# Delta heads of a two-layer decoder: the triangular solve applies L squared three times and L to the fourth is not formed

## The chip, the cores and the metric

The kernel runs on one core of one Trainium2 chip. The metric is the device time of one execution in microseconds (us); the time before is 2554.12 us, the median of three runs (2553.01 to 2554.63). A second execution was recorded by the hardware profiler; all rows below are from that one.

The engines are named as in the profile: PE multiplies matrices (PEld loads its weights), ACT, DVE and POOL work on whole tiles, SP issues the DMAs. PE writes into PSUM banks of 128x512 values, and ACT or DVE must copy a bank out before PE can use the result or write the bank again.

## The reference

The model is a decoder of two layers. The change touches the first part of it alone, the gated delta rule of layer 0, with 16 key heads and 2 value heads for each. For one value head and one chunk of tokens the reference computes (cut):

```python
M = where(tri_s, einsum('bhnci,bhndi->bhncd', k_b, k) * decay, 0.0)       # strictly lower triangular
Tinv = solve_triangular(eye + M, broadcast_to(eye, M.shape), lower=True)
u = Tinv @ v_b
w = Tinv @ (k_b * exp(g)[..., None])
attn_loc = where(tri, einsum('bhnci,bhndi->bhncd', q, k) * decay, 0.0)
def step(S, inp):
    v_new = u_i - w_i @ S
    o_i = qg_i @ S + a_i @ v_new
    S = S * exp(gl_i)[..., None, None] + einsum('bhck,bhcv->bhkv', kd_i, v_new)
```

The result is multiplied by silu(z), normalised, and projected by `W_out`. Five more stages follow, none of them touched.

## The kernel before

`delta_heads` runs over the 16 key heads. A head works on 4 batches, `NC` = 2 chunks of 128 tokens and `VR` = 2 value heads; g = 2c + a (`NG` = 4 of them) counts the pairs of chunk c and value head a. One tile of 128x512 holds the four 128x128 matrices of one g, one for each batch. So the helper `four` is always four matmuls of 128x128 into one PSUM bank.

**The inverse.** I + M is split into its diagonal 16x16 blocks and the rest, C. DVE inverts the diagonal blocks (they go through DRAM and back, which gives `TdT`), and L = Td C is what is left. L is zero from its eighth power on, so the inverse applied to a vector y is (I - L)(I + L²)(I + L⁴) Td y. For this PE forms, in two pairs of g, the matrices `LT` and `L` (negated, in `nLT` and `nL`), then `L2T` and `L2`, then `L4T`: five `four`s for each g, 20 in a head. ACT copies each one out (`empty`). I call this stretch the *formation*; it begins when `TdT` has landed.

**The solve.** `solve(s, c)` has four steps: `TdT` times the values, then `L4T`, `L2T` and `nLT` times the running `Y`, each one accumulated in the bank `ybank[a]` on top of what stands there. A step is one `four` for a = 0 and one for a = 1; ACT copies `ybank[a]` to `Y[a]` (`y_copy`) while PE works on the other a. The solve runs once for each chunk, with the matmuls `O`, `S0`, `KS` and `QS` (the state and the output) between the two.

**The order** on each engine is written out by hand. For one head PE runs: the products of keys and queries (`KK`, `KQ`, `VT`), six fills of projections for the next head, the output stage of the previous head (`end`), two more fills and four fills of z; then the formation, `F_SS` (32 short matmuls of one column that sum the squares of the next head's k and q), solve 0, `O`, `S0`, `KS`, `QS`, solve 1, `O` again and `F_KT`. `F_SS` waits for POOL's four squares (`sq_done`), which wait for ACT's silu of k and q (`silu_done`), which wait for DVE's convolutions (`conv_done`). In ACT's order silu of q stands after the copies of the first pair of g, silu of the first v after those of the second pair.

**Banks.** The ring `work` has four PSUM banks, given out by a running use number (`W_USES` = 46 a head); `wait_free` and `wait_emptied` are PE's waits for a copy out. The first bank of the solve, `ybank`, stands apart from it.

Of the kernel before, what the change touches and what calls it, by code (L numbers as in the profile page):

```python
# [18 lines left out]
P = 128  # L19
B, T, DIM = 4, 256, 256  # L20
# [229 lines left out]
VR = HV // HK  # L250
# [122 lines left out]
def delta_heads(nc, K):  # L373
# [16 lines left out]
    NG = NC * VR  # L390
    W_USES, F_USES, Y_USES = 46, 14, 8

    KK, KQ, VT, TAIL, LP = 0, 2, 4, 8, 16
    names, u = {}, LP
    for pair in range(2):
        for kind in ("LT", "L"):
            for j in range(2):
                names[kind, 2 * pair + j] = u + 2 * j + (kind == "L")
        u += 4
        for kind in ("L2T", "L2"):  # L400
            for j in range(2):
                names[kind, 2 * pair + j] = u + 2 * j + (kind == "L2")
        u += 4
        for j in range(2):
            names["L4T", 2 * pair + j] = u + j
        u += 2
    O0, S0, KS, QS, O1 = u, u + 2, u + 4, u + 6, u + 8
    O_USE = [O0, O0 + 1, O1, O1 + 1]
    assert O1 + 2 == W_USES
    OT, YO = 0, 4  # L410
    with ExitStack() as ctx:
# [40 lines left out]
        L2T = [t.sb(f"L2T{g}", [P, B * P]) for g in range(NG)]  # L452
        L4T = [t.sb(f"L4T{g}", [P, B * P]) for g in range(NG)]
        nL = [t.sb(f"nL{j}", [P, B * P]) for j in range(2)]
        L2 = [t.sb(f"L2{j}", [P, B * P]) for j in range(2)]
        junk = t.sb("junk", [P, P])
        KKm, KQm, X, Y = KX[0:2], KX[2:4], KX[0:2], KX[2:4]
        usil, ufac, ogT, oS, S = nLT, L2T, L4T, nL, L2
        sq = [M[0:2], M[2:4]]
# [110 lines left out]
        def _(pe):  # L570
# [81 lines left out]

            def solve(s, c, extra):
                for e, mats in enumerate((TdT, L4T, L2T, nLT)):
                    for a in range(VR):
                        g = 2 * c + a
                        y_step(s, a, 4 * c + e, mats[g], vpp[g] if e == 0 else Y[a])
                    if extra:
                        extra.pop(0)()

# [5 lines left out]
            def body(s, more, prev):  # L666
# [25 lines left out]
                for pair in range(2):  # L692
# [4 lines left out]
                    for g in gs:  # L697
                        work.wait_emptied(pe, s, names["LT", g])
                        work.wait_emptied(pe, s, names["L", g])
                        four(s, names["L2T", g], lambda b: unit(nL[g % 2], b), lambda b: unit(nLT[g], b))  # L700
                        four(s, names["L2", g], lambda b: unit(nLT[g], b), lambda b: unit(nL[g % 2], b))
                    for g in gs:
                        work.wait_emptied(pe, s, names["L2T", g])
                        work.wait_emptied(pe, s, names["L2", g])
                        four(s, names["L4T", g], lambda b: unit(L2[g % 2], b), lambda b: unit(L2T[g], b))
                if more:
                    fill(nxt, F_SS)
                for g in (2, 3):
                    work.wait_emptied(pe, s, names["L4T", g])

                solve(s, 0, [])
                for a in range(VR):
# [15 lines left out]
                for a in range(VR):  # L728
                    work.wait_emptied(pe, s, KS + a)
                solve(s, 1, [])  # L730
                for a in range(VR):
# [9 lines left out]
        def _(act):  # L741
# [43 lines left out]
            def solve(s, c):  # L785
                for e in range(4):
                    for a in range(VR):
                        y_copy(s, a, 4 * c + e, Y[a] if e < 3 else X[a])
# [25 lines left out]
            def body(s, more, prev):  # L814
# [15 lines left out]
                for pair in range(2):  # L830
# [4 lines left out]
                    for g in gs:  # L835
                        empty(s, names["L2T", g], L2T[g])
                        empty(s, names["L2", g], L2[g % 2])
                    for g in gs:
                        empty(s, names["L4T", g], L4T[g])
                    if more:  # L840
# [1776 lines left out]
```

## Time and profile before

| what | value |
|---|---|
| median of three runs | 2554.12 us (2553.01 to 2554.63) |
| the profiled execution | 2558.52 us, its span (first to last instruction) 2556.2 us |
| PE busy | 2280.7 us, 89% of the span |
| DVE, ACT, POOL busy | 1560.2, 1338.1, 636.1 us |
| mean granted PE clock | 0.947 of full speed |
| the stage of the delta heads | from 77 us to about 1525 us |

The profiled execution is 4.4 us above the median. A matmul of f32 operands shows as two records, so a `four` is 8 records and a step of the solve 16. "idle before" is time in which the engine did nothing before a row, with what ended it; "issue" there means that no cause shows.

### The profile page before, as it was taken

The numbers are of one execution on the slowest core, as the hardware profiler recorded it, in microseconds if no ns is written. First come the engines' busy times: TensorE is split into PE (matmuls) and PEld (weight loads), VectorE is DVE, ScalarE is ACT, GpSimd is POOL, SyncE is SP. The second block draws the span as 40 slices with busy tenths as digits, with TensorE's granted clock in tenths as the row PEclk, the third lists the DMA queues.
The fourth block names the chain that finished last, engine by engine and source line by source line (L and its number), as shares of the span: only waits on it lengthen the run. The fifth ranks groups of instructions, "written<-read, shape, count | busy, mean of one in ns | idle before, by whom it ended". The sixth has DMA issues, their size and how long they took to land. (4 is left out here: it accounts for less than half of the span.)

```text
span 2556.2 us, 41404 instructions
## 1 busy us (share of the span) xinstructions
PE 2280.7 (89%) x14516; PEld 1921.2 (75%) x14516; DVE 1560.2 (61%) x2819; ACT 1338.1 (52%) x3209; POOL 636.1 (25%) x393
## 2 busy tenths in 40 slices
PE   4799999999999998998999886799979998899978
PEld 2588778778877877877887875588756664799966
DVE  5756775775685576576568524655456666655553
ACT  4365655565665565655656552233235553566642
POOL 0332341442343234144234301000033442100010
PEclk9799999999999999999999897799989998899988
DMA  2101101111210110120120000211011000000010
GB/s 99 51 22 54 42 24 53 48 26 45 58 42 23 55 42 23 54 58 10 51 58 17 5 9 11 65 48 48 7 29 30 26 19 30 1 0 0 0 36 17
DMA packets 144870, 85.45 MB, mean 33 GB/s; under 512 B 85492, under 2 KB 123382, under 8 KB 144696
## 3 DMA queue, kind: packets, MB, share of 16 engines
q1 hardware_dynamic: 144696, 83.23, 11.5%
q8 instruction: 97, 1.59, 0.3%
q14 instruction: 77, 0.63, 0.1%
HBM read 77.82 MB, written 5.37 MB: 33 GB/s over the span
## 5 line engine op out<-in xcount | busy, mean ns | idle before, releaser
L750 ACT ACTIVATE d_padded<-d_f 64x256 f32<-64x256 f32 x512 | 193.8, 379 | 243.2 <-PE d_f L587 232.3
L783 ACT ACTIVATE d_KX<-d_y 128x512 f32<-128x512 f32 x256 | 152.9, 597 | 154.2 <-PE d_y L649 154.2
L1116 POOL TENSOR_TENSOR d_fb<-d_fb,k_minus_half 128x8 f32<-128x8 f32 x32 | 53.7, 1677 | 482.4 <-DVE d_fb L975 482.4
L2177 ACT ACTIVATE y_e<-y_s,y_nmax 128x256 f32<-128x256 f32 x256 | 119.0, 470 | 101.9 <-DVE y_nmax L2251 101.9
L2251 DVE TENSOR_REDUCE y_nmax<-y_s 128x2 f32<-128x512 f32 x128 | 88.6, 692 | 108.8 <-PE y_s L1181 108.8
L611 PE MATMUL d_f<-a_w_z,k_xnT 128*128 128x256 f32 x512 | 120.9, 391 | 17.3 <-ACT d_z L763 12.7
L2097 PEld LDWEIGHTS y_o<-y_v,y_pT 128*128 128x128 f32 x1024 | 125.6, 193 | 14.0 <-issue 12.9
L611 PEld LDWEIGHTS d_f<-a_w_z,k_xnT 128*128 128x128 f32 x512 | 96.6, 193 | 47.8 <-ACT d_z L763 18.4
L2097 PE MATMUL y_o<-y_v,y_pT 128*128 (+1 forms) x1024 | 129.8, 253 | 1.4 <-ACT y_pT L2188 1.3
L1134 POOL TENSOR_TENSOR d_at<-d_E,d_KX 128x512 f32<-128x512 f32 x64 | 121.6, 1930 | 4.9 <-DVE d_KX L1002 4.9
L1032 DVE TENSOR_TENSOR d_prod<-d_inv,d_prob 128x1 f32<-128x1 f32 (+14 forms) x240 | 113.4, 472 | 11.2 <-DMA d_prob<-scr_d 3.5
L633 PE MATMUL d_w<-d_w_out,d_L4T 128*128 128x256 f32 x512 | 117.1, 388 | 1.6 <-ACT d_L4T L811 0.6
L892 DVE TENSOR_SCALAR d_ss<-d_f 128x16 f32<-128x16 f32 x16 | 2.8, 175 | 189.1 <-PE d_f L595 189.1
L587 PE MATMUL d_f<-a_w_v,d_quarters 128*128 128x512 f32 x256 | 116.9, 600 | 0.0
L633 PEld LDWEIGHTS d_w<-d_w_out,d_L4T 128*128 128x128 f32 x512 | 98.3, 195 | 17.5 <-issue 3.5
L1100 POOL TENSOR_TENSOR d_M<-d_kT 128x512 f32<-128x512 f32 x32 | 51.5, 1629 | 194.6 <-ACT d_kT L758 194.6
L1053 DVE TENSOR_TENSOR d_nLT<-d_w,d_z 128x512 f32<-128x512 f32 x32 | 22.1, 692 | 123.4 <-PE d_w L642 123.0
L1123 POOL TENSOR_TENSOR d_L2T<-d_nLT,d_fo 128x512 f32<-128x512 f32 x64 | 92.6, 1467 | 5.8 <-DVE d_fo L980 5.8
L1139 POOL TENSOR_TENSOR d_C<-d_M,k_off_blocks 128x512 f32<-128x512 f32 x64 | 93.1, 1483 | 2.5 <-DVE d_M L1013 2.5
L1179 PE MATMUL y_s<-y_khl,y_qm 128*128 128x256 f32 x256 | 83.2, 325 | 10.8 <-DVE y_s L1163 10.8
L587 PEld LDWEIGHTS d_f<-a_w_v,d_quarters 128*128 128x128 f32 x256 | 45.7, 189 | 61.7 <-issue 37.3
L798 ACT ACTIVATE d_junk<-d_nLT 128x128 f32<-128x128 f32 x256 | 79.0, 308 | 17.9 <-DVE d_nLT L1078 4.7
(425 smaller groups left out, 6477.9 us busy)
## 6 DMA issues: line engine op xcount, KB each, us to landing
d_g_row<-g_rows SPq DMA_DIRECT2D x32, 512.0 KB, 4.5
a_w_k<-W_qkvz SPq DMA_DIRECT2D x16, 512.0 KB, 5.0
a_w_q<-W_qkvz SPq DMA_DIRECT2D x16, 512.0 KB, 5.9
a_w_v<-W_qkvz SPq DMA_DIRECT2D x16, 512.0 KB, 6.9
a_w_z<-W_qkvz SPq DMA_DIRECT2D x16, 256.0 KB, 3.4
d_w_out<-W_out SPq DMA_DIRECT2D x16, 256.0 KB, 2.9
f_w<-W1T SPq DMA_DIRECT2D x22, 128.0 KB, 2.2
f_w<-W3T SPq DMA_DIRECT2D x22, 128.0 KB, 2.3
```

The source lines that it names most:

```text
L587: last = pe.matmul(bank[:, :], own, w_in[min(j, 2)][:, k, :], start=(k == 0), stop=(k == KC - 1))
L611: last = pe.matmul(front.bank(s, f)[:, i * 256:(i + 1) * 256], xnT[:, k, columns(2 * j + i)], w_in[3][:, k, :], start=(k == 0), stop=(k == ...
L633: last = pe.matmul(work.bank(s, base + YO + j)[:, i * 256:(i + 1) * 256], unit(ogT[2 * c + a], b), w_out[:, a, :], start=(a == 0), stop=(a ...
L750: last = act.activation(padded[j % NCB][64 * half:64 * (half + 1), 2 * (f % 2) + i, TAPS - 1:], front.bank(s, f)[64 * i:64 * (i + 1), half ...
L783: act.activation(out[:, :], ybank[a][:, :], ACT.Copy).then_inc(y_read[a], 1)
L1032: ch.link(dve.tensor_tensor(prod[:, 0:i, 0:i], inv[:, 0:i, 0:i], broadcast(prob[:, i, 0:i], 1, i), ALU.mult))
L1123: pool.tensor_tensor(tile4(ufac[g]), tile4(usil[g]), col4(fo[:, g % 2, :], g // 2), ALU.mult).then_inc(uf_ready, 1)
L1134: pool.tensor_tensor(at[g][:, :], E[g][:, :], KQm[c][:, :], ALU.mult).then_inc(at_ready, 1)
L1139: pool.tensor_tensor(tile4(C[g]), tile4(M[g]), over(K["off_blocks"]), ALU.mult).then_inc(c_ready, 1)
L2097: last = pe.matmul(mixed.bank(s, 0)[:, m * XHD:(m + 1) * XHD], pT[b][:, (2 * ck + c) * P:(2 * ck + c + 1) * P], v[:, ck * B + b, bass.ds(h ...
L2177: last = act.activation(e[p][:, m, :], scored.bank(s, b)[:, c * T:(c + 1) * T], ACT.Exp, bias=nmax[p][:, 2 * b + c:2 * b + c + 1], accum_o ...
L2251: dve.tensor_reduce(nmax[s.parity][:, 2 * b:2 * b + 2], scored.bank(s, b)[:, :].rearrange("p (c k) -> p c k", c=NC), AX_X, ALU.max, negate ...
```

## The change

- `L2` and `L4T` are not formed: 3 `four`s for each g in place of 5, 12 in a head in place of 20, with 8 copies by ACT fewer.
- The solve has five steps. After y0 = Td v, `squared_once` computes L² y0 into banks of the ring (uses `D0`, `D1`), ACT copies them to `first_order`, and then L² is applied to `first_order` (which adds L⁴ y0 to the bank), L² to `Y`, and L to `Y`. That is one `four` and one copy more for each g, 4 in a head.
- `W_USES` falls from 46 to 42, so banks of the ring are given out at other numbers. Two tiles get other names (`ogT`, `carried`).
- The title of the change speaks of six fills ahead of the output stage. These stand in both kernels: the diff has no line on them.

```diff
-    W_USES, F_USES, Y_USES = 46, 14, 8
+    W_USES, F_USES, Y_USES = 42, 14, 8
...
-    O0, S0, KS, QS, O1 = u, u + 2, u + 4, u + 6, u + 8
+    D0, O0, S0, KS, QS, D1, O1 = (u + 2 * i for i in range(7))
+    D_USE = [D0, D1]
...
+        first_order = ogT[0:VR]
...
-            def solve(s, c, extra):
-                for e, mats in enumerate((TdT, L4T, L2T, nLT)):
-                    for a in range(VR):
-                        g = 2 * c + a
-                        y_step(s, a, 4 * c + e, mats[g], vpp[g] if e == 0 else Y[a])
+            def squared_once(s, c, a):
+
+                pe.wait_ge(y_read[a], s.count(Y_USES, 4 * c + 2))
+                four(s, D_USE[c] + a, lambda b: unit(L2T[2 * c + a], b), lambda b: unit(Y[a], b))
+
+            def solve(s, c):
+                for a in range(VR):
+                    y_step(s, a, 4 * c, TdT[2 * c + a], vpp[2 * c + a])
+                for a in range(VR):
+                    squared_once(s, c, a)
+                for a in range(VR):
+                    work.wait_emptied(pe, s, D_USE[c] + a)
+                    y_step(s, a, 4 * c + 1, L2T[2 * c + a], first_order[a])
+                for a in range(VR):
+                    y_step(s, a, 4 * c + 2, L2T[2 * c + a], Y[a])
+                for a in range(VR):
+                    y_step(s, a, 4 * c + 3, nLT[2 * c + a], Y[a])
...
                         four(s, names["L2T", g], lambda b: unit(nL[g % 2], b), lambda b: unit(nLT[g], b))
-                        four(s, names["L2", g], lambda b: unit(nLT[g], b), lambda b: unit(nL[g % 2], b))
-                    for g in gs:
-                        work.wait_emptied(pe, s, names["L2T", g])
-                        work.wait_emptied(pe, s, names["L2", g])
-                        four(s, names["L4T", g], lambda b: unit(L2[g % 2], b), lambda b: unit(L2T[g], b))
                 if more:
                     fill(nxt, F_SS)
                 for g in (2, 3):
-                    work.wait_emptied(pe, s, names["L4T", g])
-
-                solve(s, 0, [])
+                    work.wait_emptied(pe, s, names["L2T", g])
+
+                solve(s, 0)
...
             def solve(s, c):
-                for e in range(4):
+                for a in range(VR):
+                    y_copy(s, a, 4 * c, Y[a])
+                for a in range(VR):
+                    empty(s, D_USE[c] + a, first_order[a])
+                for e in range(1, 4):
                     for a in range(VR):
                         y_copy(s, a, 4 * c + e, Y[a] if e < 3 else X[a])
...
                     for g in gs:
                         empty(s, names["L2T", g], L2T[g])
-                        empty(s, names["L2", g], L2[g % 2])
-                    for g in gs:
-                        empty(s, names["L4T", g], L4T[g])
                     if more:
                         silu(nxt, 1 + pair)
```

PE, the formation's second pair of g and what follows it, before (`w0` to `w3` are the banks of the ring, the digits behind the other names are buffers; `d_L20` is `L2` number 0):

```order
L642 MATMUL d_w2<-d_TdT,d_C2 128x128 x4
L642 MATMUL d_w3<-d_C2,d_TdT 128x128 x4
L642 MATMUL d_w0<-d_TdT,d_C3 128x128 x4
L642 MATMUL d_w1<-d_C3,d_TdT 128x128 x4
L642 MATMUL d_w2<-d_nLT2,d_nL0 128x128 x4
L642 MATMUL d_w3<-d_nL0,d_nLT2 128x128 x4
L642 MATMUL d_w0<-d_nLT3,d_nL1 128x128 x4
L642 MATMUL d_w1<-d_nL1,d_nLT3 128x128 x4
L642 MATMUL d_w2<-d_L2T2,d_L20 128x128 x4
L642 MATMUL d_w3<-d_L2T3,d_L21 128x128 x4
L595 MATMUL d_f0<-k_ones,d_M 128x1 x16
```

The same place in the changed kernel:

```order
L640 MATMUL d_w2<-d_TdT,d_C2 128x128 x4
L640 MATMUL d_w3<-d_C2,d_TdT 128x128 x4
L640 MATMUL d_w0<-d_TdT,d_C3 128x128 x4
L640 MATMUL d_w1<-d_C3,d_TdT 128x128 x4
L640 MATMUL d_w2<-d_nLT2,d_nL0 128x128 x4
L640 MATMUL d_w3<-d_nLT3,d_nL1 128x128 x4
L593 MATMUL d_f0<-k_ones,d_M 128x1 x16
```

Four of ten `four`s are gone, and `F_SS` (into `d_f0`) comes behind six of them.

PE, solve 0, before (`d_y0` and `d_y1` are the banks `ybank`, `d_KX2` and `d_KX3` the two `Y`):

```order
L649 MATMUL d_y0<-d_vpp0,d_TdT 128x128 x4
L649 MATMUL d_y1<-d_vpp1,d_TdT 128x128 x4
L649 MATMUL d_y0<-d_KX2,d_L4T0 128x128 x4
L649 MATMUL d_y1<-d_KX3,d_L4T1 128x128 x4
L649 MATMUL d_y0<-d_KX2,d_L2T0 128x128 x4
L649 MATMUL d_y1<-d_KX3,d_L2T1 128x128 x4
L649 MATMUL d_y0<-d_KX2,d_nLT0 128x128 x4
L649 MATMUL d_y1<-d_KX3,d_nLT1 128x128 x4
```

The same place in the changed kernel:

```order
L647 MATMUL d_y0<-d_vpp0,d_TdT 128x128 x4
L647 MATMUL d_y1<-d_vpp1,d_TdT 128x128 x4
L640 MATMUL d_w0<-d_KX2,d_L2T0 128x128 x4
L640 MATMUL d_w1<-d_KX3,d_L2T1 128x128 x4
L647 MATMUL d_y0<-d_ogT0,d_L2T0 128x128 x4
L647 MATMUL d_y1<-d_ogT1,d_L2T1 128x128 x4
L647 MATMUL d_y0<-d_KX2,d_L2T0 128x128 x4
L647 MATMUL d_y1<-d_KX3,d_L2T1 128x128 x4
L647 MATMUL d_y0<-d_KX2,d_nLT0 128x128 x4
L647 MATMUL d_y1<-d_KX3,d_nLT1 128x128 x4
```

One step more, in two banks of the ring; the two a still alternate in every step.

## Rows read from the trace of the kernel before

**Rows 1.** The page, part 1, first line: busy time, share of span, instructions.

```profile
PE 2280.7 (89%) x14516; PEld 1921.2 (75%) x14516; DVE 1560.2 (61%) x2819; ACT 1338.1 (52%) x3209; POOL 636.1 (25%) x393
```

**Rows 2.** Stretch KK to LT: busy PE, PEld, DVE, ACT, POOL; clock, DMA.

```profile
441.69:483.55 41.86, 37.90 (x161) 26.26 (x161) 37.25 (x74) 22.12 (x58) 22.82 (x13) 0.96 0.09 15
```

**Rows 3.** Groups by line, PE, delta heads: records | busy, mean ns | idle before.

```profile
L642 PE MATMUL d_w<-d_TdT,d_C 128*128 128x128 f32 x512 | 71.1, 283 | 14.0 <-DMA d_TdT<-scr_t 14.0
...
L642 PE MATMUL d_w<-d_L2T,d_L 128*128 128x128 f32 x512 | 64.8, 280 | 0.0
```

**Rows 4.** Timeline of PE, one head, formation to O: start, length, what, records.

```profile
483.55 1.15 PE L642 MATMUL d_w<-d_TdT,d_C 128*128 128x128 f32 x8 [0.49 <-DMA d_TdT<-scr_t]
484.54 1.06 PE L642 MATMUL d_w<-d_C,d_TdT 128*128 128x128 f32 x8
...
490.79 2.03 PE L642 MATMUL d_w<-d_L2T,d_L 128*128 128x128 f32 x16
492.65 1.06 PE L642 MATMUL d_w<-d_TdT,d_C 128*128 128x128 f32 x8
...
501.66 3.63 PE L595 MATMUL d_f<-k_ones,d_M 128*128 128x1 f32 x32
505.15 3.30 PE L649 MATMUL d_y<-d_vpp,d_TdT 128*128 128x128 f32 x16
508.24 2.36 PE L649 MATMUL d_y<-d_KX,d_L4T 128*128 128x128 f32 x16
510.44 2.01 PE L649 MATMUL d_y<-d_KX,d_L2T 128*128 128x128 f32 x16
512.28 2.01 PE L649 MATMUL d_y<-d_KX,d_nLT 128*128 128x128 f32 x16
515.03 2.02 PE L642 MATMUL d_w<-d_KX,d_at 128*128 128x128 f32 x16 [0.73 <-issue]
```

**Rows 5.** Busy time by stretch, LT to F_SS: second and last of 15 heads.

```profile
210.47:228.59 18.12, 18.12 (x160) 18.12 (x161) 10.13 (x9) 12.36 (x21) 2.04 (x2) 1.00 0.36 117
...
1395.37:1413.49 18.12, 18.12 (x161) 18.12 (x161) 10.14 (x9) 12.35 (x21) 2.04 (x2) 1.00 0.10 30
```

**Rows 6.** Busy time by stretch, F_SS to the solve's third step: three heads, sum.

```profile
407.16:417.56 10.40, 10.40 (x66) 10.40 (x65) 5.13 (x9) 3.33 (x5) 2.90 (x1) 0.67 0.18 47
501.66:510.44 8.78, 8.78 (x67) 8.78 (x65) 5.02 (x9) 3.33 (x5) 2.90 (x1) 0.81 0.13 28
...
684.70:691.91 7.21, 7.21 (x67) 7.21 (x65) 3.45 (x7) 3.33 (x5) 2.90 (x1) 1.00 0.01 2
...
sum 135.19, PE 135.19 PEld 135.19 DVE 71.99 ACT 49.99 POOL 43.96; mean PE 9.01 PEld 9.01 DVE 4.80 ACT 3.33 POOL 2.93
```

**Rows 7.** Timeline of PE, another head, between the solves: S0, then KS.

```profile
424.01 1.95 PE L642 MATMUL d_w<-d_KX,d_kd 128*128 128x128 f32 x16
425.79 2.01 PE L642 MATMUL d_w<-d_L,d_kT 128*128 128x128 f32 x16
```

**Rows 8.** Timeline of ACT, head of rows 4: last copy of pair 0, silu.

```profile
492.85 0.60 ACT L779 ACTIVATE d_L4T<-d_w 128x512 f32<-128x512 f32 x1 [0.37 <-PE d_w L642]
493.35 1.05 ACT L758 ACTIVATE d_qT<-d_qT 128x1024 f32<-128x1024 f32 x1
```

**Rows 9.** Timeline of POOL, the same head: the squares of k and of q.

```profile
478.74 3.42 POOL L1100 TENSOR_TENSOR d_M<-d_kT 128x512 f32<-128x512 f32 x2 [9.54 <-ACT d_kT L758]
494.47 2.04 POOL L1100 TENSOR_TENSOR d_M<-d_qT 128x512 f32<-128x512 f32 x2 [12.32 <-ACT d_qT L758]
```

**Rows 10.** Timeline of DVE, the same head: convolutions, and the first row after.

```profile
479.31 3.92 DVE L875 SCALAR_TENSOR_TENSOR d_qT<-d_padded,d_tap,d_qT 128x1024 f32<-128x1024 f32 x2
...
483.27 1.29 DVE L877 SCALAR_TENSOR_TENSOR d_qT<-d_padded,d_tap,d_qT 128x1024 f32<-128x1024 f32 x1
...
505.33 0.17 DVE L892 TENSOR_SCALAR d_ss<-d_f 128x16 f32<-128x16 f32 x1 [11.52 <-PE d_f L595]
```

**Rows 11.** Timeline of PE, last head: the solve's first step.

```profile
1501.18 2.02 PE L649 MATMUL d_y<-d_vpp,d_TdT 128*128 128x128 f32 x16 [0.73 <-issue]
```

More of the change, by code:

```diff
@@ L399, in delta_heads @@
         u += 4
[L400 to L403, printed above, removed]
         for j in range(2):
-            names["L4T", 2 * pair + j] = u + j
+            names["L2T", 2 * pair + j] = u + j
         u += 2
-    O0, S0, KS, QS, O1 = u, u + 2, u + 4, u + 6, u + 8
+    D0, O0, S0, KS, QS, D1, O1 = (u + 2 * i for i in range(7))
+    D_USE = [D0, D1]
     O_USE = [O0, O0 + 1, O1, O1 + 1]
@@ L452, in delta_heads @@
         L2T = [t.sb(f"L2T{g}", [P, B * P]) for g in range(NG)]
-        L4T = [t.sb(f"L4T{g}", [P, B * P]) for g in range(NG)]
+        ogT = [t.sb(f"ogT{g}", [P, B * P]) for g in range(NG)]
         nL = [t.sb(f"nL{j}", [P, B * P]) for j in range(2)]
-        L2 = [t.sb(f"L2{j}", [P, B * P]) for j in range(2)]
+        carried = [t.sb(f"S{j}", [P, B * P]) for j in range(2)]
         junk = t.sb("junk", [P, P])
         KKm, KQm, X, Y = KX[0:2], KX[2:4], KX[0:2], KX[2:4]
-        usil, ufac, ogT, oS, S = nLT, L2T, L4T, nL, L2
+        usil, ufac, oS, S = nLT, L2T, nL, carried
+        first_order = ogT[0:VR]
         sq = [M[0:2], M[2:4]]
@@ L651, in y_step @@
                 last.then_inc(y_full[a], 1)
-            def solve(s, c, extra):
-                for e, mats in enumerate((TdT, L4T, L2T, nLT)):
-                    for a in range(VR):
-                        g = 2 * c + a
-                        y_step(s, a, 4 * c + e, mats[g], vpp[g] if e == 0 else Y[a])
-                    if extra:
-                        extra.pop(0)()
+            def squared_once(s, c, a):
[13 more added lines that the diff above has]
+                    y_step(s, a, 4 * c + 3, nLT[2 * c + a], Y[a])
             def first():
@@ L729, in body @@
                     work.wait_emptied(pe, s, KS + a)
-                solve(s, 1, [])
+                solve(s, 1)
                 for a in range(VR):
```

## The prediction

> **What bounds the kernel.** I read the page first: PE is busy for 89% of the span [rows 1], which says where to look but not what an edit is worth. The page's chain covers only the end of the program, so I took the delta heads stage by stage, with the busy time by stretch and the timeline. A head repeats every 91 us or so, and I cut it in two at the start of the formation (LT).
>
> From KK to LT, some 42 us in the head shown, DVE is busy for 37.25 us and PE for 37.90 us [rows 2], and LT itself waits for the DMA that brings `TdT`: 14.0 us over the 16 heads [rows 3], 0.49 us in the head shown [rows 4]. So this part is a chain through DVE and DMA that PE's other work just fills. The change edits nothing in it, and all of it hangs on KK, so it moves as a block.
>
> From LT on, PE alone sets the pace. In the timeline its rows stand end to end, from LT at 483.55 through `F_SS` at 501.66 to the last step of solve 0, with no idle time before any of them; the first gap is the 0.73 us ahead of O, where the last copy of the solve is waited for [rows 4]. From LT to `F_SS` PE is busy for 18.12 of 18.12 us at a granted clock of 1.00; this holds for 14 of the 15 heads that have an `F_SS` [rows 5]. What leaves this part leaves the time.
>
> **The formation, minus 7.14 us a head.** Between the second `four` (484.54) and the ninth (490.79) lie seven `four`s in 6.25 us, 0.893 us each [rows 4]. Of 20 there stay 12, so 8 x 0.893 = 7.14 us go. A wait could take their place where a `four` needs a copy that was just begun. Before, that was so for the second L4T: the pair took 1.86 us (490.79 to 492.65), 0.07 us over two `four`s [rows 4]. Now the second L2T of a pair stands in the same relation to the copy of its L, so I let the 0.07 us stand and count it on neither side. L2T waits for copies that were begun two `four`s earlier, as before. So LT to `F_SS` becomes 18.12 - 7.14 = 10.98 us. In the bounds this term is 7.0 to 7.2.
>
> **The solve, plus 3.68 us a head.** Each solve gets one step more. A step at full clock takes 1.84 us (510.44 to 512.28 [rows 4]): two `four`s, 1.79 us, and 0.05 us of the handover, since the copy of one a runs while PE works on the other. The new step goes through banks of the ring, and PE waits for their copies by another pair of semaphores; the nearest rows for that handover are S0 and KS, where KS waits for ACT's copies of two ring banks in the same alternation: 424.01 to 425.79, 1.78 us [rows 7]. I take 1.84, two times, 3.68 us; bounds 2 x 1.78 and, with another 0.05 for the second wait, 2 x 1.89.
>
> **What hides the rest.** ACT has four copies fewer a head and sits idle between copies (0.37 us ahead of the one shown [rows 8]), so its queue gets shorter. The silu of v now comes under `F_SS` as before. DVE has been idle for 11.52 us when the result of `F_SS` reaches it [rows 10]; that covers the 7.14 us by which it comes earlier. The banks of D0 are those whose copies were taken during the formation, and D1 uses the banks of KS, for which PE waits there anyway. SP's loads and POOL's later work hang on events that move as a block. If one of these covers were gone, the cost would show as idle time before a PE row.
>
> **F_SS and the squares, plus 0 to 0.97 us.** The tightest place. `F_SS` needs POOL's squares of q, and these need ACT's silu of q, which follows the last copy of pair 0: it runs from 493.35 to 494.40 [rows 8], 10.85 us behind LT. Four `four`s fewer ahead of it make that 7.28. (Its convolution ends at 484.56, 1.0 us behind LT [rows 10].) Before, the two squares took 2.04 us with DVE idle; those of k, under DVE's convolutions, took 3.42 [rows 9]. Now q's squares fall under the last convolution, which ends about 10.3 us behind LT (505.33 - 11.52 [rows 10]). With 0.07 to start and 3.42 they end 10.77 us behind LT, 0.2 before `F_SS` is due at 10.98. I take no wait. As the dear end, let each square first sit out a whole operation of DVE: 2 x (1.02 + 1.29) = 4.62 [rows 9, 10], which gives 11.95, a wait of 0.97 us. DVE is slowed in return (3.92 us for two operations of 1.29 [rows 10]), which its idle time covers.
>
> The Trainium skill (SBUF — State Buffer, Who interferes with whom) says that a DVE instruction with two SBUF inputs and a GpSimd instruction that reads SBUF exclude each other for the whole of an instruction, and that issue order decides who blocks. The squares of k, 3.42 against 2.04 us, agree that they disturb each other but lie nearer to the cheap end than to one wait for each. By that rule of the Trainium skill in full the time would be that of the first rival below.
>
> **The clock.** Behind `F_SS`, whose matmuls have one column, the granted clock falls to its lower level, 1.2 of 2.4 GHz: the stretch from `F_SS` to the third step takes 7.21 us at a clock of 1.00, 8.78 at 0.81 and 10.40 at 0.67, in 2, 9 and 4 of the 15 heads (values within 0.06), 135.19 in all [rows 6]. Against 15 x 7.21 that is 27.0 us, 1.80 a head. The cause stays, so the loss stays; but how it falls on each head may change. If the mean moves by 0.4 us, which is a head in four going to the next value, that is 6 us.
>
> **Sum.** -7.14 + 3.68 = -3.46 us a head, in all 16 heads; the last one has no `F_SS` and waits 0.73 us ahead of its solve [rows 11], now for L2T in place of L4T. 16 x 3.46 = 55.4 us. The profiled execution, 2558.5 us, would become 2503.1; the median lies 4.4 us lower, 2554.1 - 55.4 = 2498.7, so **2499 us**. The step price (16 x 0.12 us), the formation's bounds (16 x 0.1) and the clock (6) make the forecast's own range 2491 to 2507.
>
> **Rivals.**
> - *F_SS waits for the squares.* For it: 0.2 us of slack in my sum. Against it: the price of k's squares. 15 x 0.97 = 14.6 us back: 2513 us. Chance 0.12.
> - *The clock stays low through solve 0, and the kernel gets slower.* The solve has one handover more behind the dip. At half clock two `four`s take 1.79 us more; if all five steps ran so, a head would lose 8.9 us in place of 1.80, and the net is -3.46 + 7.1 = +3.6 us in 15 heads and -3.5 in the last: 2605 us. It turns the sign from a loss of 5.3 us a head, three steps wholly at half clock. Against it: the worst of 15 heads lost 3.2 us [rows 6], and the third step runs at 1.84 us again [rows 4]. Chance 0.03. The Trainium skill (TensorE: Matmul & The Clock Gate, A second HAM failure mode: psum-queue depth-cycling) says that short idle times between groups of matmuls, as PSUM banks are cycled through, can make the clock go up and down; steps of 1.84 us with 0.05 us of handover do not show it.
> - *The new handovers are not covered.* If each of the two on either side of a new step cost the 0.73 us of the one uncovered wait [rows 4], four a head make 2.92 us, and 0.54 x 16 = 8.6 us are left: 2546 us. Against it: the two a alternate in the new step too. Chance 0.03.
> - *The gain comes back at LT.* If `TdT` were late for a reason that does not hang on KK, PE would wait there: 2554 us. No row of the part before LT shows such a reason; 0.02.
> - *It does not do what it says.* The six fills stand in both kernels and are no edit; the rest of the title is in the code. No chance of its own.
>
> **How the numbers follow.** The forecast has 0.80. The range goes from its lower end to the first rival, 2491 to 2514; left out are the other three rivals, 0.08, and about 0.1 of the forecast's own. Within 0.2% of the time before (5.1 us, about what a measurement can tell from no change) lies only the gain that comes back: same 0.02, slower 0.03, faster 0.80 + 0.12 + 0.03 = 0.95.
>
> **What would show it.** Right: LT to `F_SS` 11.0 us, no idle time before `F_SS`; five steps in solve 0 with the last three 1.84 us apart; KK to LT as before; F_SS to the third step still about 9 us on average. Wrong: idle time before the first `F_SS` row (first rival), a granted clock under 0.67 behind it (second), gaps before the D and y rows (third), or LT's wait for `TdT` grown by 3 us (fourth).

## The result, and the profile after

The changed kernel takes 2487.74 us (median of four runs, 2483.33 to 2491.58) against 2554.38 us for the kernel before in the same comparison: a ratio of 0.9734, 95% interval 0.9719 to 0.9749. The prediction was 2499 us with a range of 2491 to 2514. The sign and the terms of the sum held; the kernel came out 11 us faster than forecast, 3 us below the range, by a term that the sum did not have. The profiled execution of after is 2491.58 us, its span 2489.5 us, 66.7 us under the span of before.

The first line of the page's part 1 (busy time, share of the span, instructions), to be read beside [rows 1]: PE has lost 62 us and keeps its share of 89%.

```profile
PE 2218.8 (89%) x14004; PEld 1858.6 (75%) x14004; DVE 1577.8 (63%) x2819; ACT 1299.9 (52%) x3145; POOL 650.7 (26%) x393
```

The timeline of PE in the fifth head, formation to O, answers to [rows 4] (start, length, line, what, records, idle time before):

```profile
466.88 1.15 PE L640 MATMUL d_w<-d_TdT,d_C 128*128 128x128 f32 x8 [0.81 <-DMA d_TdT<-scr_t]
467.87 1.06 PE L640 MATMUL d_w<-d_C,d_TdT 128*128 128x128 f32 x8
...
475.99 2.03 PE L640 MATMUL d_w<-d_nLT,d_nL 128*128 128x128 f32 x16
477.85 3.63 PE L593 MATMUL d_f<-k_ones,d_M 128*128 128x1 f32 x32
481.34 2.60 PE L647 MATMUL d_y<-d_vpp,d_TdT 128*128 128x128 f32 x16
483.73 3.06 PE L640 MATMUL d_w<-d_KX,d_L2T 128*128 128x128 f32 x16
486.62 2.01 PE L647 MATMUL d_y<-d_ogT,d_L2T 128*128 128x128 f32 x16
488.47 2.01 PE L647 MATMUL d_y<-d_KX,d_L2T 128*128 128x128 f32 x16
490.31 2.01 PE L647 MATMUL d_y<-d_KX,d_nLT 128*128 128x128 f32 x16
493.05 1.13 PE L640 MATMUL d_w<-d_KX,d_at 128*128 128x128 f32 x8 [0.73 <-issue]
```

LT to `F_SS` is 10.97 us with no idle time in it (18.12 before). Solve 0 has five steps, the last three 1.85 and 1.84 us apart, and the only idle time is the old 0.73 us ahead of O.

The terms of the sum, from the busy time by stretch, 15 heads each. Ahead of `PE` stands the total of the stretches. LT to `F_SS`, before and then after:

```profile
sum 273.54, PE 273.53 PEld 273.50 DVE 148.04 ACT 184.39 POOL 30.55; mean PE 18.24 PEld 18.23 DVE 9.87 ACT 12.29 POOL 2.04
```

```profile
sum 166.52, PE 166.49 PEld 166.48 DVE 157.10 ACT 111.67 POOL 47.29; mean PE 11.10 PEld 11.10 DVE 10.47 ACT 7.44 POOL 3.15
```

`F_SS` to the start of PE's last record of solve 1, so both solves with the clock's loss in them, before and then after:

```profile
sum 421.55, PE 410.54 PEld 407.99 DVE 166.28 ACT 235.90 POOL 99.05; mean PE 27.37 PEld 27.20 DVE 11.09 ACT 15.73 POOL 6.60
```

```profile
sum 476.46, PE 465.47 PEld 462.92 DVE 176.03 ACT 271.70 POOL 99.06; mean PE 31.03 PEld 30.86 DVE 11.74 ACT 18.11 POOL 6.60
```

The formation lost 107.0 us, 7.13 a head (7.14 forecast); the solves grew by 54.9, 3.66 a head (3.68 forecast). With the last head (-7.2 and +3.7) that is -55.6 us, where the prediction's sum said -55.4. So the change itself did what was forecast, and 11.1 us more went somewhere else.

They went in the stretch KK to LT, in five heads of sixteen: those that come right behind a turn of the loop (heads 4, 6, 8, 10, 12, counted from 0; the loop runs six times over two heads). Busy time by stretch of these heads (length, then PE, PEld, DVE, ACT, POOL, then clock, DMA share, GB/s), before; the first of the five is [rows 2]:

```profile
624.04:666.59 42.55, 38.94 (x161) 27.30 (x161) 36.98 (x74) 21.67 (x57) 22.67 (x13) 0.92 0.09 14
...
sum 212.48, PE 191.77 PEld 133.55 DVE 185.90 ACT 109.49 POOL 113.50; mean PE 38.35 PEld 26.71 DVE 37.18 ACT 21.90 POOL 22.70
```

and after:

```profile
600.48:639.70 39.22, 36.34 (x161) 24.66 (x161) 36.53 (x74) 21.97 (x56) 21.89 (x13) 1.00 0.10 15
...
sum 199.59, PE 185.41 PEld 126.62 DVE 183.90 ACT 110.03 POOL 111.27; mean PE 37.08 PEld 25.32 DVE 36.78 ACT 22.01 POOL 22.25
```

12.9 us less. The other eleven heads take the same in both kernels, before and then after:

```profile
sum 436.76, PE 386.79 PEld 261.88 DVE 410.57 ACT 234.59 POOL 234.03; mean PE 35.16 PEld 23.81 DVE 37.32 ACT 21.33 POOL 21.28
```

```profile
sum 436.63, PE 387.15 PEld 262.13 DVE 410.39 ACT 234.57 POOL 234.09; mean PE 35.20 PEld 23.83 DVE 37.31 ACT 21.32 POOL 21.28
```

The 1.8 us that are left are spread over the start, the hand-overs from head to head and the later stages, and go the other way.

The timeline of PE shows what is gone. KK of head 4 and, behind it, of head 5, before:

```profile
441.69 1.26 PE L642 MATMUL d_w<-d_kT 128*128 128x128 f32 x9 [1.58 <-issue]
444.50 1.66 PE L642 MATMUL d_w<-d_kT 128*128 128x128 f32 x7 [1.54 <-issue]
...
532.82 1.95 PE L642 MATMUL d_w<-d_kT 128*128 128x128 f32 x16
```

KK of head 4, after:

```profile
426.69 2.05 PE L640 MATMUL d_w<-d_kT 128*128 128x128 f32 x16 [1.55 <-issue]
```

Before, PE pauses twice behind a turn: ahead of KK (1.53 to 1.95 us), and again behind the ninth of its 16 records, in all five heads (1.54, 1.36, 2.21, 2.26 and 1.92 us, 9.3 in all). For neither pause do the semaphores show a cause ("issue"). The second is gone in the changed kernel; the first is in both. A head that is not behind a turn has neither. Behind the second pause the granted clock falls too: it is 0.92 to 0.96 over the stretch before, against 1.00 in three of the five heads after and 0.96 in two. The 12.9 us are the pause and the lower clock together; how they divide is not shown (see after_s234).

The view of the DMA queues for 442.0 to 443.1 us of before has a packet of the instruction queue in it, 16384 bytes long (packets, MB, share):

```profile
q8 instruction: 1, 0.02, 5.4%
```

It starts 0.4 us behind KK and lands at 443.03, 1.5 us ahead of the row at 444.50. The same packet stands 0.5 us behind KK in the changed kernel, and there PE goes on without it. The first theory follows from that. PE's instructions come in blocks of 16384 bytes, 256 instructions. In the kernel before, the loop's first instruction lies some 22 instructions ahead of the end of its block (an estimate: nine records and their nine weight loads are 18, and a few waits stand among them). So PE, after the turn, has these nine records to run and then stands until the next block is there. The changed kernel has 120 instructions fewer on PE ahead of the loop (a count of the two programs, 2470 and 2350: 32 matmuls fewer, four instructions each, and 8 waits more). Its loop begins that much earlier in a block, at about 114 by the same estimate, and the next block is there in time.

The Trainium skill (Runtime: NRT & Kernel Launch, Instruction fetch mechanics) says that instructions are refilled in blocks of 16 KiB, 256 of them, and that a taken branch to a target outside the fetched window makes the engine wait for a fetch. The packets of 16384 bytes and the first pause, 1.53 to 1.95 us in the five heads, agree. Of a second pause that depends on the target's place in its block it says nothing.

### The profile page after: what moved, and what is told of

The parts are those of the page before. It is cut to its first block and busy times, and to the rows that moved or that the text cites. A ratio compares the mean times of both kernels' runs of the same rounds, so it can differ in the third digit from the quotient of the medians.

```text
span 2489.5 us, 40380 instructions
## 1 busy us (share of the span) xinstructions
PE 2218.8 (89%) x14004; PEld 1858.6 (75%) x14004; DVE 1577.8 (63%) x2819; ACT 1299.9 (52%) x3145; POOL 650.7 (26%) x393
## 5 line engine op out<-in xcount | busy, mean ns | idle before, releaser
L631 PE MATMUL d_w<-d_w_out,d_ogT 128*128 128x256 f32 x512 | 117.1, 388 | 0.6
L631 PEld LDWEIGHTS d_w<-d_w_out,d_ogT 128*128 128x128 f32 x512 | 98.4, 195 | 16.0 <-issue 2.7
L1079 DVE TENSOR_TENSOR d_nLT<-d_w,d_nL 128x512 f32<-128x512 f32 x32 | 22.0, 688 | 129.4 <-PE d_w L640 129.4
L879 DVE SCALAR_TENSOR_TENSOR d_vT<-d_padded,d_tap,d_vT 128x1024 f32<-128x1024 f32 x64 | 92.1, 1440 | 2.3
```

The costliest lines, as they stand in the source:

```text
L631: last = pe.matmul(work.bank(s, base + YO + j)[:, i * 256:(i + 1) * 256], unit(ogT[2 * c + a], b), w_out[:, a, :], start=(a == 0), stop=(a ...
L879: link(dve.scalar_tensor_tensor(out=y, in0=src[:, :, k:k + T], scalar=w[:, j, k:k + 1], in1=y, op0=ALU.mult, op1=ALU.add))
```

## The experiments

Medians and ratios; each ratio is against runs of the kernel before on the same chip.

| kernel | median us | ratio to before | 95% interval |
|---|---|---|---|
| changed kernel | 2487.74 | 0.9734 | 0.9719 to 0.9749 |
| before_s0 | 2548.26 | 0.9983 | 0.9967 to 0.9999 |
| after_s234 | 2506.03 | 0.9817 | 0.9788 to 0.9846 |
| after_s0 | 2490.39 | 0.9754 | 0.9737 to 0.9771 |
| before_s64 | 2545.90 | 0.9961 | 0.9947 to 0.9975 |
| after_hint | 2485.32 | 0.9741 | 0.9725 to 0.9758 |
| before_hint | 2556.31 | 0.9997 | 0.9986 to 1.0008 |
| before_hint64 | 2541.25 | 0.9920 | 0.9896 to 0.9944 |
| after_early | 2554.30 | 0.9992 | 0.9977 to 1.0006 |
| after_wide | 2476.25 | 0.9696 | 0.9681 to 0.9711 |
| after_wide128 | 2464.06 | 0.9621 | 0.9604 to 0.9638 |
| early_wide128 | 2499.67 | 0.9768 | 0.9752 to 0.9784 |
| wide128_hint | 2455.88 | 0.9595 | 0.9579 to 0.9611 |

### The loop's place in a block

One edit, with the place 0, 64 or 234 (`END`, `eng` as in the kernel). The place is that of the loop's first instruction on PE in its block of 256; padding ahead of the loop makes it, and the loop itself is the same:

```diff
-            with eng.Fori(1, END) as pair:
+            engines = bass.OrderedEngineSet([eng.engine])
+            turned = nc.Fori(1, END, engines=engines, head_slot={mybir.EngineType.PE: 0}) if eng.engine == mybir.EngineType.PE else eng.Fori(1, END)
+            with turned as pair:
```

**before_s0.** 

> The kernel before, with one thing altered: PE's copy of the loop over pairs of heads begins at the first place of a block of 256 instructions; padding ahead of the loop does it, and the loop's instructions are the same. The trace of before shows, in the five heads that start right behind a turn of the loop (heads 4, 6, 8, 10, 12), a second pause of PE of 1.36 to 2.26 us after the first nine matmuls of the head, with a packet of 16384 bytes on the instruction queue that lands just before PE goes on; KK to LT takes 41.86 to 43.08 us there and 39.8 in the other heads. Theory one (the instructions behind the ninth matmul lie in the next block, which is still on its way): with the loop at the first place of a block the pause goes and KK to LT falls to about 40 us in those heads, 12 to 13 us in all, time about 2541. Theory two (the pause has to do with how the head before ended, its longer formation and shorter solve): nothing changes, 2554 within 2 us, five pauses as before.

The pause is gone and the five heads come to 199.4 us (199.6 in the changed kernel). Stretch KK to LT, the five heads, then the other eleven:

```profile
sum 199.42, PE 183.28 PEld 123.30 DVE 184.40 ACT 110.65 POOL 109.41; mean PE 36.66 PEld 24.66 DVE 36.88 ACT 22.13 POOL 21.88
```

```profile
sum 442.14, PE 388.68 PEld 263.67 DVE 415.67 ACT 235.96 POOL 234.09; mean PE 35.33 PEld 23.97 DVE 37.79 ACT 21.45 POOL 21.28
```

Theory one holds for the pause: -13.1 us where 12 to 13 were expected. But the time fell by 4 to 6 us only, to 2548 and not to 2541. The eleven heads lost 5.4 us, which neither theory had foreseen; that is the question for before_s64.

**after_s234.** 

> The changed kernel, with PE's copy of the loop begun at place 234 of a block of 256 instructions, about where the kernel before has it; padding ahead of the loop does it. Theory one (place of the loop's first instruction in its block): the second pause of 1.4 to 2.3 us comes back in the five heads behind a turn, KK to LT there is 42 to 43 us again, time about 2500 (2487.7 plus 12 to 13). Theory two (the shorter formation and longer solve of the change took the pause away): none comes back, 2488 within 2 us.

The pause came back in all five heads, 1.43 to 2.08 us long. PE's timeline, KK of head 4:

```profile
424.16 1.38 PE L642 MATMUL d_w<-d_kT 128*128 128x128 f32 x10 [1.68 <-issue]
427.47 1.65 PE L642 MATMUL d_w<-d_kT 128*128 128x128 f32 x6 [1.94 <-issue]
```

The five heads together take what they took before. Two of them, heads 8 and 10 (the clock stands third from the right), and the sum of the five:

```profile
780.29:820.65 40.36, 36.53 (x160) 24.77 (x161) 37.06 (x74) 22.10 (x58) 22.79 (x13) 1.00 0.09 15
954.29:997.47 43.18, 38.73 (x160) 26.95 (x161) 36.84 (x74) 21.85 (x56) 22.79 (x13) 0.92 0.09 14
...
sum 212.50, PE 193.00 PEld 134.23 DVE 185.32 ACT 109.25 POOL 112.97; mean PE 38.60 PEld 26.85 DVE 37.06 ACT 21.85 POOL 22.59
```

That the sums agree to 0.02 us is chance. Head 8 has the pause, 1.43 us, but not the lower clock, and it took 40.36 us; in before_s0, without the pause, four of the five heads took 39.75 to 39.79. The four heads here with a clock of 0.92 took 42.72 to 43.19. That points to the fall of the clock behind the pause as the dearer part, by one head alone.

The time is 6 us above what theory one expected. In the profile 1.7 of these are in the eleven heads, again, and the solves took 5.3 us more than in after, by how often the clock fell behind `F_SS` in this execution.

**after_s0.** 

> The changed kernel, with PE's copy of the loop begun at the first place of a block of 256 instructions. Theory one: the changed kernel already has no second pause, so 2488 within 2 us; and this kernel against the kernel before with its loop at the same place is the change alone, which then comes to the sum of the prediction, 55 us (16 heads times 7.14 less 3.68), within 2. Theory two: the pair of kernels differs by 67 us as the two kernels do.

2490.39 us, no second pause, 199.62 us in the five heads. Against before_s0 on the same chip the change is worth 57.9 us, of which 5.4 are the loss of before_s0 in its eleven heads: between 52 and 58, so the sum of the prediction (55) and not 67. The theory that the shorter formation took the pause away is out.

**before_s64.** 

> The kernel before, with PE's copy of the loop begun at place 64 of a block of 256 instructions. With the loop at the first place the five pauses behind a turn went (KK to LT of heads 4, 6, 8, 10, 12: 212.46 to 199.44 us in all), but the other heads lost 5.4 us: in heads 3, 5, 7, 9, 11 and 13 a packet of 16384 bytes on the instruction queue ran 2.4 to 3.7 us ahead of LT, while the eight transfers that bring TdT are on the way, and LT came 0.7 to 1.2 us later. Theory (such a packet holds up a transfer of TdT): 64 instructions further the packets run ahead of the transfers, LT is not held up, KK to LT is about 199.5 us in the five heads and 437 in the other eleven, time 2541. Rival (those 0.8 us come from something else that the shifted loop brings): KK to LT of the eleven stays at 442, time 2546 to 2548.

The rows at LT of head 5 in PE's timeline, in before and then in before_s0:

```profile
572.64 1.16 PE L642 MATMUL d_w<-d_TdT,d_C 128*128 128x128 f32 x8 [0.39 <-DMA d_TdT<-scr_t]
```

```profile
570.64 1.16 PE L644 MATMUL d_w<-d_TdT,d_C 128*128 128x128 f32 x8 [1.17 <-DMA d_TdT<-scr_t]
```

The wait for `TdT` is 0.78 us longer. The DMA view of the stretch ahead of it in before_s0, 568.1 to 569.4 us, has an instruction packet and, issued in the same stretch, a transfer of `TdT` that took 2.9 us to land where 2.0 to 2.2 are usual:

```profile
q8 instruction: 1, 0.02, 4.6%
...
d_TdT<-scr_t SPq DMA_DIRECT2D x1, 16.0 KB, 2.9
```

With the loop 64 places further on the packets run elsewhere. The five heads, then the eleven:

```profile
sum 200.44, PE 183.20 PEld 123.34 DVE 184.64 ACT 110.98 POOL 109.43; mean PE 36.64 PEld 24.67 DVE 36.93 ACT 22.20 POOL 21.89
```

```profile
sum 436.69, PE 387.23 PEld 262.17 DVE 410.43 ACT 234.79 POOL 233.96; mean PE 35.20 PEld 23.83 DVE 37.31 ACT 21.34 POOL 21.27
```

Both losses are gone: the span is 12.3 us under that of before, the ratio 0.9961, which is 10 us. The theory holds, and it is the rows that decide: 2545.90 us by itself lies above the 2541 expected and next to the rival's 2546 to 2548. Over all runs, a packet of this queue (taken to be PE's, since its packets move with PE's loop) started within the 5 us ahead of LT in eight heads, six in before_s0 and two in after_s234, and in these eight LT came 0.75 to 1.22 us late. How a packet holds up a transfer is not in the rows.

### The first pause: a hint at the back edge

```diff
+            turned = nc.Fori(1, END, engines=engines, hint_back_edge=True)
```

**after_hint.** 

> The changed kernel with a hint ahead of the loop's back edge on every engine that the turn is about to be taken; nothing else is altered. In the traces of both kernels the first matmul of a head behind a turn starts after a gap of 1.5 to 2.0 us that ends for no reason that the profile shows. Theory one extended (that gap too is instructions on their way): the hint lets them come earlier, the gap falls below 0.5 us in five heads, and the time by 6 to 9 us, to 2479 to 2482. Rival: the gap is the work of turning itself, or VectorE and the transfers set the start of the head; then no change, 2488 within 2 us.

PE's timeline, the end of head 3 and KK of head 4: the gap is gone.

```profile
425.34 0.60 PE L600 MATMUL d_f<-k_ident,d_kT 128*128 128x128 f32 x4
425.77 1.95 PE L642 MATMUL d_w<-d_kT 128*128 128x128 f32 x16
```

From PE's last record of solve 1 to KK, the five turns took 16.52 us in place of 26.54. The median, 2485.32, lies above the 2479 to 2482 expected, and the ratio to before, 0.9741, is not under the 0.9734 of the changed kernel. In the profile the first three heads took 1.3 us more from KK to LT (about as much more in before_hint), for a reason not followed up, and the solves 3.5 us more by the clock. The gain is clear only on top of wide128, below.

**before_hint.** 

> The kernel before with the hint ahead of the loop's back edge on every engine. In the changed kernel the hint took the gap of 1.5 to 2.0 us ahead of the first matmul behind a turn (five heads, 26.54 to 16.52 us from the last step of the solve to KK). Theory (both pauses are instructions on their way): with the hint the two packets of a turn run some 4 us earlier, so the second pause of before goes too: KK to LT of the five heads falls from 212.5 to about 200, the gaps ahead of KK by 10 us, time 2554 less 13 to 23, so 2531 to 2541. Rival (the second pause has another cause): only the gap ahead of KK goes, the second pause of 1.4 to 2.3 us stays in the five heads, 2545 to 2550.

Both expectations failed. On PE nothing changed:

```profile
443.67 1.26 PE L644 MATMUL d_w<-d_kT 128*128 128x128 f32 x9 [1.77 <-issue]
446.47 1.86 PE L644 MATMUL d_w<-d_kT 128*128 128x128 f32 x7 [1.54 <-issue]
```

**before_hint64.** 

> The kernel before with the hint and with PE's loop begun at place 64 of a block. The hint alone changed nothing on PE in the kernel before (packets of the turn at -2.7 and +0.3 us around KK with and without it), where the loop begins some 22 instructions ahead of the end of a block, and took the gap away in the changed kernel, where it begins about 120 instructions further from it. Theory (the hint works on PE unless the loop's first instruction lies close to the end of its block): both pauses go, the gaps ahead of KK fall by 10 us against the same kernel without the hint, time 2546 less 6 to 10, 2536 to 2540. Rival (it works on PE for another reason that only the changed kernel has): the gaps stay, 2546 within 3.

With the loop at place 64 the hint works in the kernel before as well; KK of head 4 starts without a gap and runs through:

```profile
444.12 1.95 PE L645 MATMUL d_w<-d_kT 128*128 128x128 f32 x16
```

The turns fell from 25.84 (before_s64) to 16.52 us, and the ratio from 0.9961 to 0.9920 (2541.25 us, just above the 2536 to 2540 expected). So it is the place, not the kernel, that decides whether the hint does anything. Why it does nothing 22 instructions ahead of the end of a block stays open.

### What a wait at F_SS would have cost

The prediction's first rival was `F_SS` waiting for POOL's squares. In the changed kernel POOL's timeline has the squares of q under DVE's convolutions, as forecast, 3.22 us long and done at 477.45, 0.40 us ahead of `F_SS`:

```profile
474.23 3.22 POOL L1104 TENSOR_TENSOR d_M<-d_qT 128x512 f32<-128x512 f32 x2 [9.99 <-ACT d_qT L761]
```

```diff
+                    if pair and more:
+                        fill(nxt, F_SS)
                     for g in gs:
                         work.wait_emptied(pe, s, names["LT", g])
...
-                if more:
-                    fill(nxt, F_SS)
```

**after_early.** 

> The changed kernel with F_SS issued one step earlier, ahead of the two L2T of the second pair. In the changed kernel the squares of q end 0.40 us ahead of F_SS (477.45 against 477.85 in the fifth head), so the change as it is pays no wait. If that is all the room there is, F_SS that is due 1.8 us earlier waits for the squares 1.4 to 1.5 us in 15 heads: 21 to 23 us more, 2509 to 2511, with idle time ahead of the first F_SS row that ends with POOL. Rival (the squares end early for lack of anything that asks for them, and the first rival of the prediction was never close): no idle time, 2488 within 3 us.

PE's timeline has the wait of the size expected, and a second one ahead of the solve, since nothing covers the last copies of L2T any more:

```profile
587.92 6.19 PE L593 MATMUL d_f<-k_ones,d_M 128*128 128x1 f32 x32 [1.36 <-POOL d_M L1104]
593.97 3.76 PE L640 MATMUL d_w<-d_nLT,d_nL 128*128 128x128 f32 x16
598.46 3.75 PE L647 MATMUL d_y<-d_vpp,d_TdT 128*128 128x128 f32 x16 [0.73 <-issue]
```

So 0.40 us was all the room there was. But the price is three times the expected one: 66 us (0.9992 less 0.9734, of 2554), 4.4 us a head for 2.1 us of idle time. The stretch inside `F_SS`, 590.20 to 593.97, the one behind it and the first step of the solve (clock third from the right):

```profile
590.20:593.97 3.77, 3.77 (x20) 3.77 (x19) 0.00 (x0) 0.00 (x0) 0.00 (x0) 0.50 0.00 0
593.97:598.46 4.49, 3.76 (x17) 3.49 (x18) 4.21 (x8) 1.29 (x3) 2.90 (x1) 0.50 0.05 9
598.46:602.01 3.55, 3.55 (x17) 3.55 (x17) 0.92 (x2) 1.45 (x2) 0.00 (x0) 0.50 0.90 283
```

The granted clock is at its lower level (1.2 of 2.4 GHz) from within `F_SS` to the end of the solve's first step. So the mechanism of the prediction's first rival exists: `F_SS` waits when it is due before the squares are done. The rival put a wait of 0.97 us at 0.97 us; after what a wait cost here that is likely too low, but a wait at the old place of `F_SS` was not run.

### What the clock falls behind

The prediction took the fall of the clock behind `F_SS` as given, 27 us over 15 heads. `F_SS` is 16 matmuls (they are 32 as records only). Here they multiply with 32 or 128 equal columns of ones in place of one (128 shown, where later matmuls overwrite what is too wide; with 32 the step from one to the next is 32 columns and nothing overlaps):

```diff
-                            last = pe.matmul(bank[:, j * NT + m:j * NT + m + 1],
+                            last = pe.matmul(bank[:, 24 * (j * NT + m):24 * (j * NT + m) + P],
...
-                                             K["ones"][:, 0:1], start=True, stop=True)
+                                             K["ones"][:, :], start=True, stop=True)
...
-                front.emptied(dve.tensor_scalar(ss[:, :], front.bank(s, F_SS)[:, 0:2 * NT], QK_EPS, None, ALU.add),
+                front.emptied(dve.tensor_scalar(ss[:, :], front.bank(s, F_SS)[:, 0:48 * NT:24], QK_EPS, None, ALU.add),
```

**after_wide** (32 columns). 

> The changed kernel, where the 32 matmuls of F_SS multiply with 32 equal columns of ones in place of one, each into its own 32 columns of the bank; VectorE reads every 32nd. The prediction put the fall of the granted clock behind F_SS (27 us over 15 heads in the kernel before, 26.8 in the changed one) down to matmuls of one column. Theory: with 32 columns the clock stays at 1.00 through solve 0, F_SS itself takes 3.5 us as now since the loading of weights sets its pace, and all or most of the 27 us go: 2461 to 2466. Rival (the clock falls for what comes after F_SS, or for another reason): the stretch from F_SS to the fourth step stays at a clock of 0.86 to 0.76 and the time at 2488 within 3 us. If 32 columns are slower than a load of weights, F_SS gets longer and part is given back.

**after_wide128.** 

> The changed kernel, where each matmul of F_SS multiplies with 128 equal columns of ones, as wide as those of a step of the solve; matmul i writes 128 columns from column 24 x i on, so the next one overwrites all but the first 24, and VectorE reads every 24th. With 32 columns the loss behind F_SS fell from 26.9 to 11.5 us over 15 heads in the profile and eight heads had none. Theory (narrow matmuls are what the clock falls for): with 128 columns no head loses any, the solves take 476 us in all in place of 503, the time is 2461 within 4. Rival (a part of the fall has another cause, such as the handover of the first steps): some heads go on losing 1.6 us as with 32 columns, 2470 to 2476.

With 128 columns `F_SS` takes 3.57 us in all 15 heads (start of one to start of the solve; 3.49 with one column, where the clock stayed up). `F_SS` to the last record of solve 1, 15 heads, with 32 columns and then with 128 (476.46 us with one, above):

```profile
sum 461.06, PE 450.05 PEld 447.44 DVE 176.06 ACT 271.74 POOL 99.05; mean PE 30.00 PEld 29.83 DVE 11.74 ACT 18.12 POOL 6.60
```

```profile
sum 450.08, PE 439.07 PEld 436.32 DVE 176.08 ACT 272.06 POOL 99.15; mean PE 29.27 PEld 29.09 DVE 11.74 ACT 18.14 POOL 6.61
```

With 128 columns every head takes 29.97 to 30.12 us, the time of a head with the clock at 1.00 throughout (26.28 in the two heads of before that had no fall, plus two steps of 1.84). With 32 columns eight heads do and seven lose 1.6 us: 11.5 us in place of 26.9, so for 32 columns the expectation was too good and its rival too bad. The width of the matmuls in `F_SS` was the cause of the loss; with 128 the time is 2464 us against the 2461 expected.

**early_wide128.** 

> F_SS one step earlier, as in the run that did this alone, and with 128 columns. Alone, the early F_SS cost 4.4 us a head where the two new idle times of PE (1.36 us ahead of F_SS, 0.73 us ahead of the solve) come to 2.1; the granted clock was at its lower level from F_SS to the first step of the solve. Theory A (the clock falls for the narrow matmuls alone): with 128 columns it stays up, and the early F_SS costs 15 x 2.1 = 31 us over the kernel with 128 columns at the old place: about 2492. Theory B (the idle time ahead of F_SS is by itself enough for the clock to fall): F_SS and the next steps run at the lower clock as before, 2535 to 2555.

The same two waits, 1.36 and 0.73 us, and now the clock of the stretch from `F_SS` to the L2T of the second pair is 1.00:

```profile
562.47:566.14 3.67, 3.67 (x32) 3.67 (x33) 1.02 (x1) 0.00 (x0) 0.00 (x0) 1.00 0.02 4
```

It costs 29 us by the spans (2494.2 against 2464.9) and 36 by the medians, 2.0 to 2.4 us a head: the idle time and little else. Theory A holds, though the median, 2499.67, lies above the 2492 that it expected. The wait alone does not bring the clock down. Narrow matmuls do, and with a wait ahead of them the clock falls earlier, within `F_SS`, and stays down for longer.

**wide128_hint.** 

> The changed kernel with 128 columns in F_SS and the hint at the loop's back edge on all engines. If the two gains are independent, the time of the run with 128 columns alone less 5 to 10 us (five gaps of 1.5 to 2.0 us ahead of KK): 2451 to 2456. If the hint does nothing here, as it did in the kernel before, the time is that of 128 columns alone.

The two gains add: 8.2 us under after_wide128 on the same chip, with 450.10 us from `F_SS` to the last record of solve 1 and no gap at the turns. At 2455.88 us, a ratio of 0.9595 (0.9579 to 0.9611), it is the fastest kernel of this study and beats both kernels of the case.

## Why the prediction missed by 11 us

- **The formation, the solve and the sum** were right: -7.13 and +3.66 us a head, -55.6 in all against -55.4.
- **What hides the rest** held. DVE sat idle 2.98 us before the result of `F_SS` (11.52 in [rows 10]), and no new idle time stands before a PE row from LT to O.
- **F_SS and the squares**: no wait, with 0.40 us of room where 0.2 was forecast. The squares took 3.22 us under the convolutions, not the 4.62 of the dear end, in which each square sits out a whole operation of DVE. The 3.42 us of [rows 9] lie about midway between 2.04 and 4.62, not nearer to the cheap end as the prediction read them, and its dear end adds up to 11.97 us, not 11.95; neither changes the forecast. What a wait at this place would have cost beyond its length was left out (after_early).
- **The clock**: the loss behind `F_SS` stayed at 27 us, as forecast.
- **The step that failed** is in the part on what bounds the kernel: from KK to LT "the change edits nothing in it, and all of it hangs on KK, so it moves as a block". It rests on one head, the fifth [rows 2], and the fifth is one of five that took 41.9 to 43.1 us, where nine of the others took 39.7 to 40.1 (the first and the last head have other work in the stretch). That difference stood in the trace of before, with a pause in KK that nothing explained, and the prediction took no notice of it. The change does edit what these heads depend on: the number of instructions ahead of the loop, and with it the place of the loop in its block. That is worth 12.9 us, shown in both directions (before_s0 and before_s64 lose the pause, after_s234 brings it back), and there was no term and no bound for it; with the 1.8 us lost elsewhere it makes the 11 us. Its sign was luck: the changed kernel with its loop at another place (after_s234) takes 212.5 us in the five heads in place of 199.6, so another count of instructions could have given the gain back or, from a better place before, lost as much. That the fetch of a block is what PE stands for fits the packets and every place tried; it is not seen directly.
- **The range**: its bounds as listed add up to 9.5 us, and 8 were taken; 9.5 would not have reached the measured time either.
- **The rivals**: none came true. What would have shown it was in the last part, "KK to LT as before", and it is the item that the trace of after denies.

## What to carry to other kernels

Before saying that an unedited stretch moves as a block, lay the same stretch of all repetitions side by side: where those behind a loop's turn differ from the rest, the time may hang on where the code lies, as here, and then an edit that changes the count of instructions ahead of the loop can change it. A wait on PE can cost more than its own length where narrow matmuls follow it (4.4 us a head for 2.1 here): look at the granted clock there first. The matmuls of one column in `F_SS`, which take 3.49 us with one column and with 32, could be made 128 wide for 0.08 us a head, and that was worth 24 to 29 us where the whole change brought 67.

## What was not expected of the hardware

- Behind a turn PE can stand twice. The second pause, 1.36 to 2.26 us, came when the loop's first instruction lay some 22 instructions ahead of the end of a 256-instruction block (set so in after_s234, estimated in before), and never at places 0, 64 or about 114. In after_s234 it cost some 0.6 us in the one head in which the clock stayed at 1.00 behind it, and about 3 us or more in the four in which the clock was 0.92.
- An instruction packet of 16384 bytes beside small transfers delays them: LT came 0.75 to 1.22 us late in all eight heads where one ran within 5 us ahead of it.
- The hint at the back edge took 2 us off each turn in the three kernels whose loop begins elsewhere in its block, and nothing off in the one where it begins some 22 instructions ahead of the end.
- The granted clock behind `F_SS`: a loss of 27 us over 15 heads with one column, 11 with 32 and none with 128, while `F_SS` took 3.49, 3.49 and 3.57 us where no fall fell into it; and with 1.36 us of idle time ahead of it the clock was down to 0.50 within `F_SS` with one column, and stayed at 1.00 with 128.
